# Chunk-wise first loads and products, and the last FFN interleaved with the last head, in a gated cross-attention kernel

## The edit

At the start the keys of head 0 come first, chunk by chunk of the context as it lands (`first_keys`), then the four turns; the first group's values go chunk by chunk of the weights into four banks (`first_values`), interleaved with the queries and scores of head 0. The loads are reordered (wk alone first on ACT's queue; contexts, x, wq, wv on SP's), ScalarE makes a small Copy ahead of its first wait, VectorE subtracts for the first keys' weights, and pieces 2 and 3 are loaded in slot 2. In block 3, the dense tiles of block 2 leave slots s = 17 to 20: tile 0 goes into the last slot, tiles 1 to 3 between and behind the last two attentions, as do parts of the last output products (`output_heads`). The last FFN is split into row and LoRA parts (`dense_rows`, `dense_lora`), interleaved with its turns and lora, and jobs get banks from a table `PLACE` with more banks than two. The sum of the arithmetic is the same.

```diff
 def dense_at(n):
     b, s = divmod(n, H)
-    return (b - 1, DENSE.index(s)) if n < SLOTS and b > 0 and s in DENSE else None
+    if b == BLOCKS - 1:
+        return (b - 1, 0) if n == LAST else None
+    return (b - 1, DENSE.index(s)) if 0 < b < BLOCKS and s in DENSE else None
...
-FIRST_JOBS = [("v", 0, t) for t in range(PB)] + [("turn", LEAD, 0, t) for t in range(PB)]
-LAST_JOBS = ([("o", GROUPS - 1, t) for t in range(PB)] + [("turn", FFN, BLOCKS - 1, t) for t in range(PB)]
-             + [("lora", BLOCKS - 1, p) for p in range(2)] + [("dense", BLOCKS - 1, t) for t in range(PB)])
+FIRST_JOBS = [("turn", LEAD, 0, t) for t in range(PB)] + [("v", 0, t) for t in range(PB)]
+END = BLOCKS - 1
+LAST_JOBS = ([("dense", END - 1, t) for t in range(1, PB)] + [("o", GROUPS - 1, t) for t in range(PB)]
+             + [("turn", FFN, END, 0), ("turn", FFN, END, 1), ("lora", END, 0), ("turn", FFN, END, 2),
+                ("turn", FFN, END, 3), ("dense", END, 0), ("dense", END, 1), ("lora", END, 1), ("dense", END, 2),
+                ("dense", END, 3)])
 ALL_JOBS = FIRST_JOBS + [j for n in range(SLOTS) for j in jobs_in(n)] + LAST_JOBS
 NUMBER = {j: i for i, j in enumerate(ALL_JOBS)}
+PLACE = {j: f"vo{i % 2}" for i, j in enumerate(ALL_JOBS)}
+for _t in range(PB):
+    PLACE["turn", LEAD, 0, _t] = ("s0", "s1", "q", "s0")[_t]
+    PLACE["v", 0, _t] = ("vo0", "vo1", "pv0", "pv1")[_t]
+    PLACE["o", GROUPS - 1, _t] = PLACE["dense", END, _t] = ("q", "k", "s0", "s1")[_t]
+    PLACE["turn", FFN, END, _t] = ("pv0", "pv1", PLACE["dense", END - 1, 2], PLACE["dense", END - 1, 3])[_t]
+for _p in range(2):
+    PLACE["lora", END, _p] = f"pv{_p}"
+FREED = {}
+for _i, _j in enumerate(ALL_JOBS):
+    FREED[_j] = max([i + 1 for i in range(_i) if PLACE[ALL_JOBS[i]] == PLACE[_j]], default=0)
...
             for c in range(2):
                 load(xn[c][:, :], ctxt[c], lead_ct_in[c])
-                load(acc[0][:, c, :], x[c], x_in[c])
             for c in range(2):
                 load(stage[c][:, :], ctxt[2 + c], stage_in[c])
-                load(acc[0][:, 2 + c, :], x[2 + c], x_in[2 + c])
+            for t in range(PB):
+                load(acc[0][:, t, :], x[t], x_in[t])
+            load(flat(raw_q[:, :, :]), wq[0], raw_q_in)
+            for c in range(C):
+                load(acc[1][:, c, :], wv[c], lead_wv_in[c])
...
             bias(0)
+            load(g_in[:, 0:1], g_xattn.to_broadcast([P, 1]), gate_in)
+            load(g_in[:, 1:2], g_ffn.to_broadcast([P, 1]), g1_in)
             bias(1)
+            load(starts_i[:, :], lora_starts.to_broadcast([P, NL + 1]), starts_in)
+            load(lconst[:, :], lora_const, const_in)
             head(1)
             raw_pair(1)
-            piece(2)
-            piece(3)
...
+                if n == 2:
+                    piece(2)
+                    piece(3)
+                elif at:
                     piece(at[0] + 2)
...
+            for t in range(1, PB):
+                store(END - 1, t)
             for t in range(PB):
-                store(BLOCKS - 1, t)
+                store(END, t)
...
+            def first_keys(c):
+                if c == 0:
+                    pe.wait_ge(wk_lo, 1)
+                if c < 2:
+                    pe.wait_ge(lead_ct_lo, c + 1)
                 else:
-                    pe.wait_ge(stage_lo, 8 * b)
+                    pe.wait_ge(stage_lo, c - 1)
+                mm = mm3(pe, k_bank[:, :], parts(k_w, slice(None), c, slice(None)),
+                         parts(ct[0], slice(None), c, slice(None)), c == 0, c == C - 1)
+                if c == C - 1:
+                    mm.then_inc(k_ps, 1)
+
+            def first_values(c):
+                pe.wait_ge(wv_lo, c + 1)
+                for t in range(PB):
+                    mm = mm3(pe, bank_of(("v", 0, t))[:, :], parts(ct[0], slice(None), c, cols(t, P)),
+                             parts(v_w, slice(None), c, slice(None)), c == 0, c == C - 1)
+                    if c == C - 1:
+                        mm.then_inc(vo_ps, 1)
...
+            def output_heads(g, t, heads):
+                for h in heads:
+                    mm = mm3(pe, bank_of(("o", g, t))[:, :], parts(ot[(G * g + h) % OT_BUFS], slice(None), cols(t, P)),
                              parts(o_w, slice(None), h, slice(None)), h == 0, h == G - 1)
-                mm.then_inc(vo_ps, 1)
+                return mm
...
             def dense(b, t):
+                dense_rows(b, t)
+                dense_lora(b, t)
+
+            def dense_rows(b, t):
                 job = ("dense", b, t)
                 if t == 0:
                     pe.wait_ge(stage_lo, 8 * min(b + 1, BLOCKS - 1) + C)
-                wait(pe, vo_free, NUMBER[job] - 1)
+                wait(pe, vo_free, FREED[job])
                 f_w = ct[0 if b == BLOCKS - 1 else b % 2]
                 for c in range(C):
                     mm3(pe, bank_of(job)[:, :], parts(xt[b % 2], slice(None), c, cols(t, P)),
                         parts(f_w, slice(None), c, slice(None)), c == 0, False)
+
+            def dense_lora(b, t):
+                job = ("dense", b, t)
                 pe.wait_ge(lora_lo, 2 * b + t // 2 + 1)
                 mm3(pe, bank_of(job)[:, :], parts(lo_t, slice(None), t // 2, cols(t % 2, P)),
                     parts(b_w, slice(None), slice(None)), False, True).then_inc(vo_ps, 1)
...
             def slot(n):
-                if n > 0:
-                    queries(n)
-                    keys(n)
-                    main_job(n, 0)
-                    main_job(n, 1)
+                queries(n)
+                keys(n)
+                main_job(n, 0)
+                main_job(n, 1)
...
+            for c in range(C):
+                first_keys(c)
             pe.wait_ge(ident_done, 2)
             for t in range(PB):
-                values(0, t)
-            keys(0)
-            for t in range(PB):
                 turn(LEAD, 0, t)
+            first_values(0)
             queries(0)
-            for n in range(SLOTS):
+            first_values(1)
+            scores(0)
+            first_values(2)
+            first_values(3)
+            for n in range(1, SLOTS):
                 slot(n)
+
+            last = GROUPS - 1
+            dense(END - 1, 1)
+            pe.wait_ge(wo_back, 16 * G * (last - FIRST_GROUPS + 1))
+            for t in range(2):
+                pe.wait_ge(ot_lo, SLOTS - 1)
+                output_heads(last, t, range(G - 1))
+            dense(END - 1, 2)
             attention(LAST)
-            for t in range(PB):
-                output(GROUPS - 1, t)
-            for t in range(PB):
-                turn(FFN, BLOCKS - 1, t)
-            for p in range(2):
-                lora_inner(BLOCKS - 1, p)
-            for t in range(PB):
-                dense(BLOCKS - 1, t)
+            dense(END - 1, 3)
+            pe.wait_ge(ot_lo, SLOTS)
+            for t in range(2):
+                output_heads(last, t, range(G - 1, G)).then_inc(vo_ps, 1)
+            pe.wait_ge(score_done, SLOTS)
+            for t in range(2, PB):
+                output_heads(last, t, range(G)).then_inc(vo_ps, 1)
+            turn(FFN, END, 0)
+            turn(FFN, END, 1)
+            pe.wait_ge(vo_free, NUMBER["turn", FFN, END, 0] + 1)
+            dense_rows(END, 0)
+            lora_inner(END, 0)
+            dense_rows(END, 1)
+            turn(FFN, END, 2)
+            turn(FFN, END, 3)
+            dense_lora(END, 0)
+            dense_lora(END, 1)
+            pe.wait_ge(vo_free, NUMBER["turn", FFN, END, 2] + 1)
+            dense_rows(END, 2)
+            lora_inner(END, 1)
+            dense_rows(END, 3)
+            dense_lora(END, 2)
+            dense_lora(END, 3)
...
-            for c in range(C):
-                load(acc[1][:, c, :], wv[c], lead_wv_in[c])
-            load(flat(raw_k[:, :, :]), wk[0], raw_k_in)
-            load(flat(raw_q[:, :, :]), wq[0], raw_q_in)
-            load(g_in[:, 0:1], g_xattn.to_broadcast([P, 1]), gate_in)
-            load(g_in[:, 1:2], g_ffn.to_broadcast([P, 1]), g1_in)
-            load(starts_i[:, :], lora_starts.to_broadcast([P, NL + 1]), starts_in)
-            load(lconst[:, :], lora_const, const_in)
-            for c in range(C):
+            def first_context(c):
                 if c < 2:
                     act.wait_ge(lead_ct_in[c], 16)
                     hi(ct[0][0][:, c, :], xn[c][:, :], lead_ct_hi)
                 else:
                     act.wait_ge(stage_in[c - 2], 16)
                     hi(ct[0][0][:, c, :], stage[c - 2][:, :], stage_hi)
+
+            def first_weights_v(c):
                 act.wait_ge(lead_wv_in[c], 16)
                 hi(v_w[0][:, c, :], acc[1][:, c, :], wv_hi)
+
+            load(flat(raw_k[:, :, :]), wk[0], raw_k_in)
+            act.wait_ge(half_done, 1)
+            act.activation(gate[:, 0:1], minus_half[:, 0:1], ACT.Copy).then_inc(table_done, 1)
             weights_k(0)
+            for c in range(C):
+                first_context(c)
```

(171 more changed lines are left out.)

## What the kernel has to compute

```python
# x: 32 batches x 64 rows x 512; ctx the same shape; 32 heads of 128 (Wq, Wk, Wv: 512 x 4096; Wo: 4096 x 512)
q, k, v = layernorm(x) @ Wq, ctx @ Wk, ctx @ Wv                  # split into heads
probs = softmax(q @ k.T / sqrt(128) + position_bias, masked)     # 64 x 64 for each batch and head
x = x + tanh(g_xattn) * ((probs @ v) @ Wo)
n = layernorm(x)
lora = (n @ A[adapter].T) @ B[adapter].T where the batch has an adapter, else 0     # rank 16
x = x + tanh(g_ffn) * (n @ weight.T + bias + lora)
```

## Where the time went without the edit

| what | value |
|---|---|
| median of 3 runs | 1790.84 us (1790.4 to 1793.89) |
| the profiled execution's own time | 1791.13 us |
| its span in the trace | 1789.5 us |
| PE busy / DVE / ACT / POOL | 97% / 69% / 35% / 34% |
| PE's share of the chain that ended last | 93% |
| PE busy in 0 to 20 us, mean granted clock | 5.29 us, 1.00 |
| PE busy in 20 to 40 us | 16.60 us, 0.94 |
| PE busy in 40 to 60 us | 11.41 us, 0.76 |
| PE busy in 60 to 80 us | 18.25 us, 0.88 |
| PE busy in 1710 to 1730 us | 17.47 us, 1.00 |
| PE busy in 1730 to 1750 us | 8.22 us, 0.51 |
| PE busy in 1750 to 1770 us | 15.54 us, 0.84 |
| PE busy in 1770 to 1790 us | 16.12 us, 0.93 |
| DMA in 0 to 60 us | 11.55 MB, up to about 400 GB/s |

### Its profile

How to read it: one execution, slowest core, us unless ns; L and a number is a source line. 1 busy time by engine, 2 the same in 40 slices (tenths; PEclk the granted TensorE clock), 3 DMA queues, 4 the chain that set the end, 5 groups by cost and what they waited for, 6 DMA issues and landing times.

```text
span 1789.5 us, 25056 instructions
## 1 busy us (share of the span) xinstructions
PE 1734.0 (97%) x8656; PEld 1470.3 (82%) x8656; DVE 1230.5 (69%) x2648; ACT 618.3 (35%) x1224; POOL 615.1 (34%) x812
## 2 busy tenths in 40 slices
PE   5899999999999999999999999999999999999977
PEld 4688888878888888888888888888888888888866
DVE  4677777877776775677767776577767777666663
ACT  3454444444333332233323333233332333223320
POOL 3565656564323322233223322233232322122220
PEclk9899999999999999999999999999999999999988
DMA  4877676866554544545454554455554554445420
GB/s 144 301 251 274 241 277 240 290 248 225 193 188 170 201 154 159 189 166 201 158 187 167 192 178 153 165 191 184 179 173 175 191 174 159 154 159 191 162 95 24
DMA packets 111456, 336.50 MB, mean 188 GB/s; under 512 B 13361, under 2 KB 13489, under 8 KB 111330
## 3 DMA queue, kind: packets, MB, share of 16 engines
q1 hardware_dynamic: 109890, 333.30, 53.1%
q10 hardware_dynamic: 1440, 1.59, 0.3%
HBM read 263.54 MB, written 71.30 MB: 187 GB/s over the span
## 4 chain that ended last, share of the span: by engine, by line
PE 93%; DVE 3%; issue 2%; POOL 1%; ACT 1%; ACTq 0%; DMA 0%; SPq 0%; DVEq 0%
PE vo_bank L275 14%; PE vo_bank L276 14%; PE vo_bank L277 14%; PE q_bank L275 7%; PE q_bank L277 6%; PE q_bank L276 6%; PE k_bank L275 6%; PE k_bank L276 6%; PE k_bank L277 6%; PE pv_two L280 5%; PE s_two L280 5%; PE pv_two L281 2%; PE s_two L281 2%; PE vo_bank L527 1%; DVE score L830 0%
## 5 line engine op out<-in xcount | busy, mean ns | idle before, releaser
L1062 POOL TENSOR_TENSOR score<-score,row_max 128x256 f32<-128x256 f32 x128 | 78.6, 614 | 833.2 <-DVE row_max L835 833.2
L997 POOL TENSOR_TENSOR ot_lo<-attn,ot_hi 128x512 fp32r<-128x512 f32 x128 | 165.3, 1291 | 149.0 <-ACT ot_hi L591 149.0
L275 PE MATMUL vo_bank<-wv,ct_hi 128*128 128x512 f32 x512 | 200.5, 392 | 14.7 <-POOL wv L997 14.7
L275 PE MATMUL q_bank<-xt_hi,wq 128*128 128x512 f32 x512 | 210.2, 411 | 1.4 <-DVE xt_lo L762 1.4
L275 PE MATMUL vo_bank<-wo,ot_hi 128*128 128x512 f32 x512 | 200.4, 391 | 3.7 <-POOL ot_lo L997 3.5
L277 PE MATMUL q_bank<-xt_hi,wq 128*128 128x512 f32 x512 | 202.4, 395 | 0.0
L276 PE MATMUL q_bank<-xt_lo,wq 128*128 128x512 f32 x512 | 201.5, 394 | 0.0
L276 PE MATMUL vo_bank<-wv,ct_hi 128*128 128x512 f32 x512 | 200.2, 391 | 0.0
L277 PE MATMUL vo_bank<-wv,ct_lo 128*128 128x512 f32 x512 | 200.1, 391 | 0.0
L277 PE MATMUL vo_bank<-wo,ot_lo 128*128 128x512 f32 x512 | 200.0, 391 | 0.0
L276 PE MATMUL vo_bank<-wo,ot_hi 128*128 128x512 f32 x512 | 199.9, 390 | 0.0
(11 more groups left out here) (109 smaller groups left out, 3722.5 us busy)
## 6 DMA issues: line engine op xcount, KB each, us to landing
wv<-wv_split SPq DMA_DIRECT2D x96, 512.0 KB, 5.3
wq<-wq_split SPq DMA_DIRECT2D x96, 512.0 KB, 3.3
wk<-wk_split SPq DMA_DIRECT2D x96, 512.0 KB, 3.8
wo<-wo_split SPq DMA_DIRECT2D x96, 512.0 KB, 5.2
raw_bias<-in_pair_bias SPq DMA_DIRECT2D x64, 256.0 KB, 5.7
wq_split<-wq SPq DMA_DIRECT2D x32, 512.0 KB, 2.9
wk_split<-wk SPq DMA_DIRECT2D x32, 512.0 KB, 4.1
wv_split<-wv SPq DMA_DIRECT2D x32, 512.0 KB, 5.8
```

Of the source, the lines that this page charges most:

```text
L275: pe.matmul(to, left[0], right[0], start=first, stop=False)
L997: pool.tensor_tensor(to, src, f32(of), ALU.subtract).then_inc(done, 1)
L1062: pool.tensor_tensor(score[:, :, :], score[:, :, :], row_max[:, :].unsqueeze(2).to_broadcast([P, PB, S]), ALU.subtract).then_inc(shift_don ...
```

## On the chip

The kernel now needs 2.2% less time.

The changed kernel takes 1750.77 us (median of 4 runs, 1750.39 to 1751.64); the kernel before took 1790.62 us in the same comparison. The ratio is 0.9775, 95% interval 0.9758 to 0.9792: 39.9 us faster. The forecast was 1760 us with a range of 1750 to 1770, so the gain of 31 us was put 9 us too small.

A forecast was written before the change was run, and what follows sets the result against it. TensorE was taken to bound the kernel, with time to win only at its two ends: 1790.8 - 13 (start) - 20 (end) = 1757.8 us, called 1760 after taking 2 us off the gain for new VectorE waits; range 1750 to 1770.

The forecast's parts named there:

- The direction and its reason: Whole kernel: faster, chance 0.96, because TensorE is busy nearly the whole middle and idles only at the two ends.
- 16 us of waits: End: of 18.4 us of TensorE waits, 2.5 us stay behind the transposes, so 16 us are won.
- 4 us of clock: End: some 20 matmuls behind the waits took 0.43 us; at 0.2 us less each they give 4 us.
- the four waits counted: End: TensorE's waits of 8.3, 4.1, 3.5 and 2.5 us, together 18.4 us.
- The four tiles of 3.4 us each: Block 3 and end: dense tiles leave TensorE-bound slots, winning 13.8 us there, paid for in waits for pt, ot_lo, scores.
- first matmul earlier: Start: with keys first, the first matmul comes at about 7 us, winning 7 to 8 us of the 14.7 us wait.
- waits around the transposes: Start: a new wait for the transposes, about 4 us, takes back half of the gain from the earlier first matmul.
- waits ahead of the later scores: Start: 5 to 6 of 8.7 us won; values fill head 0's softmax and head 2's weights load earlier.
- matmuls at the higher clock: Start: matmuls running at 0.23 instead of 0.43 us win 4 us.
- The 2 us taken off for VectorE's fixed order: End: new waits where dense additions stand ahead of the last head's steps on VectorE cost 2 us of gain.
- The way to slower: First slots bound by transfers: slot 3 some 18 us later, end giving 13 instead of 20, 1796 us; slower had chance 0.02.
- The 17 MB said to be needed before slot 3: Start, slower case: 17 MB needed before slot 3, coming at 186 GB/s instead of near 400.

## Afterwards

### Why the prediction was right in direction and range, and too small by 9 us

**Main cause.** The kernel is bound by TensorE in its middle, and the change took waits off TensorE at both ends: of 40.5 us of span, 30.1 us are idle time of TensorE (55.5 us before, 25.4 after) and 10.4 us are the same matmuls done in less time, since the granted clock falls behind fewer waits: behind the last head's scores it read 0.55 before and 1.00 after. With the new end alone the kernel took 1767.86 instead of 1790.12 us, so the end is worth 22.3 us and the start 1767.86 - 1750.77 = 17.1. At the end the largest single part is the dense tiles held back: with them put back into their old slots alone, the changed kernel took 1765.12 instead of 1750.77 us, 14.4 us more. With the last FFN in its old order alone it took 7.2 us more. The split output products and the larger table of banks were not tried alone.

**The direction and its reason held.** The forecast said that time can only be won at the two ends, since TensorE is busy in between. From slot 117 to slot 127 both kernels take 127.60 us.

**The end: 16 us of waits and 4 us of clock, 20 in all, were forecast; 23.4 came.** The waits were nearly right: 18.8 us before (18.4 in the four waits counted, 0.4 ahead of the LoRA products), 2.5 after, 16.3 gained. The four tiles of 3.4 us each left slots that were bound by TensorE, which gave 13.6 us as said. The term of the sum that was too small is the clock: 23.4 - 16.3 = 7.1 us, where 4 were forecast. The count of "some 20 matmuls" at 0.43 instead of 0.23 us fits the first dip of the clock: the last scores, the last attention and the last output products together took 18.2 us without their waits before and 13.8 after, 4.4 less. It left out a second dip: between 1762 and 1772 us the granted clock was 0.66, and the last turns and LoRA products, 7.9 us without their waits, took 4.7 after, 3.2 less. About 0.6 us went the other way, as the dense tiles took a little longer in their new places. Filler matmuls in the old waits, with no work moved, bear the clock out as a cause by itself: 1787.23 against 1790.12 us, ratio 0.9985 (0.9976 to 0.9994), with the granted clock at 0.93 instead of 0.55 behind the last scores. With the last FFN in its old order alone the changed kernel took 1757.95 us; in its trace the waits ahead of turns were 3.7 us, and the end lost about as much in slow matmuls as in waits, 2.7 us each.

**The start: 13 us were forecast; 18.2 came by slot 3, 17.1 in the end.** Term by term:

| step | forecast | measured |
|---|---|---|
| first matmul earlier | 7 to 8 | 14.7 - 6.2 = 8.5 |
| waits around the transposes | -4 (new) | (2.0 + 1.4) - (1.3 + 1.4) = 0.7 |
| wait of the first scores for qt_lo | not counted | 1.4 |
| waits ahead of the later scores | 5 to 6 | 8.7 - 5.7 = 3.0 |
| matmuls at the higher clock | 4 | 18.2 - 13.6 = 4.6 (what the waits leave over; the matmuls are the same) |

The step that failed is the new wait of about 4 us for the transposes. The kernel before already had 3.4 us of such waits, behind the values; now they are 2.7. Those of the old trace should have been set against the new ones. It hid an error the other way, at the scores of head 1. The forecast gave them 5 to 6 us because the values fill head 0's softmax and the weights of head 2 load earlier. Both parts are true: with the two LoRA loads put back ahead of those weights the changed kernel took 1759.06 us, with the scores of head 0 behind all values 1759.11 us, each 8.3 more. Up to 1.7 us of each stood in its trace already at the queries of head 0, where the clock was lower; the changed kernel with only the last FFN in its old order shows such a shift too, 1.4 us there and 0.7 by slot 3. But the two chains run side by side, and only the slower one is a wait. In the kernel before it was the load queue, as ScalarE's timeline shows:

```profile
55.56 0.63 ACT L591 ACTIVATE wq<-raw_q 128x512 fp32r<-128x512 f32 x1 [3.74 <-DMA raw_q<-in_wq]
...
57.14 0.58 ACT L591 ACTIVATE kt<-k_bank 128x512 fp32r<-128x512 f32 x1
```

In the changed kernel it is VectorE, which between the value subtractions and the queries of head 1 makes its constants:

```profile
31.37 1.38 DVE L850 TENSOR_TENSOR v_lo<-pv_two,v_hi 128x512 fp32r<-128x512 f32 x2
32.80 0.48 DVE L985 MEMSET stage<- 128x512 f32 x1
...
35.50 1.23 DVE L998 TENSOR_SCALAR seg_j<-lconst,starts_f 128x32 f32<-128x32 f32 x1
...
37.64 0.68 DVE L850 TENSOR_TENSOR qt_lo<-q_bank,qt_hi 128x512 fp32r<-128x512 f32 x1
...
40.21 0.69 DVE L850 TENSOR_TENSOR kt<-k_bank,kt 128x512 fp32r<-128x512 f32 x1
```

The scores start at 41.01, right behind the last of these lines. The 4.9 us of constants stand in this chain, and 4.2 us of wait are left. ScalarE has the high part of the keys ready at 37.52 us:

```profile
36.92 0.60 ACT L669 ACTIVATE kt<-k_bank 128x512 fp32r<-128x512 f32 x1 [0.56 <-PE k_bank L297]
```

VectorE needs 0.69 us behind it, so by an estimate from these lines the scores could not start before 38.2 us, and moving the constants away would win at most 41.0 - 38.2 = 2.8 us of the wait. It was not tried.

**The 2 us taken off for VectorE's fixed order did not come.** The dense additions stand ahead of the last head's steps, yet between the last scores and the end TensorE waits only 2.5 us, 1.5 of them for ot_lo and 1.0 for xt_lo.

**The way to slower, first slots bound by transfers at 186 GB/s, did not come either.** From 20 to 40 us DMA moved 262 GB/s, and slot 3 starts 18.2 us earlier, not later. The 17 MB said to be needed before slot 3 were too many: when slot 3 began, DMA had moved 14.4 MB in the kernel before (198 GB/s over 72.8 us) and 14.1 MB in the changed one (258 GB/s over 54.6 us). The rate was off as well: the first 60 us of the kernel before have a mean of 181 GB/s, 10.9 MB; 186 GB/s and 11.55 MB are those of the first 62 us. An estimate from these figures puts slot 3 at 14.1 to 14.4 MB through 186 GB/s, 76 to 77 us, some 3 to 5 us later than in the kernel before and not 18.

**Between slots 3 and 113, 1.1 us are lost.** The traces show where: in slots 25 and 26 the changed kernel takes 1.4 us more. In both kernels TensorE waits 1.9 us there for acc ahead of a transpose; before, the granted clock stays at 1.00 behind this wait, after, it falls. The window rows of the 4.3 us behind it, before and then after:

```profile
366.70:371.00 4.30, 4.28 (x29) 3.97 (x30) 3.33 (x8) 1.20 (x2) 0.13 (x2) 1.00 0.98 379
348.80:353.00 4.20, 4.18 (x22) 4.10 (x23) 3.17 (x7) 1.03 (x2) 0.02 (x1) 0.60 1.01 396
```

It is not the new start that does this: with the new end alone, and with filler matmuls alone, the clock falls at this place too. Why it falls in one trace and not in another is not shown.

The miss adds up: the start gave 17.1 instead of 13, the end 23.4 instead of 20, and 2 us were taken off for nothing, 4.1 + 3.4 + 2 = 9.5 us, against 1760 - 1750.8 = 9.2.

### What to carry to other kernels

Where one engine is busy nearly all of the time, look at the stretches at the start and the end where it isn't, and fill them with independent work held back from slots that this engine binds. Price such work twice, once by the wait that it fills and once by the clock of the matmuls behind, for every dip of the granted clock and not just the deepest. Before a new wait is entered in the sum, look whether the old trace has the same one at another place. Where several chains end in one wait, price the chain that is second before you count the whole wait as won, and look what else stands in the fixed order of the engine at its end.

### What the runs showed of the hardware that was not expected

**Some small VectorE operations took as long as a GpSimd subtraction that they met.** In the changed kernel the same operation on 128x32 elements took 0.24 us beside an idle GpSimd and 1.23 us beside a subtraction (GpSimd 35.40 for 1.29 us); with the scores of head 0 put later, three in a row took 1.2 us. The normalisations at the start, 0.97 us for two before GpSimd begins subtracting, took 2.89 us for two under it:

```profile
10.97 0.97 DVE L955 TENSOR_SCALAR xn<-acc,mean_var,rstd 128x512 f32<-128x512 f32 x2
12.55 2.89 DVE L955 TENSOR_SCALAR xn<-acc,mean_var,rstd 128x512 f32<-128x512 f32 x2 [0.60 <-POOL rstd L1121]
...
12.48 1.26 POOL L1096 TENSOR_TENSOR wv<-acc,wv 128x512 fp32r<-128x512 f32 x1
13.71 1.44 POOL L1096 TENSOR_TENSOR wq<-raw_q,wq 128x512 fp32r<-128x512 f32 x1
```

SBUF — State Buffer, section "SBUF: two separate sides", of the Trainium skill says that VectorE and GpSimd share a pair of ports as an exclusive lock, held for a whole instruction, where VectorE's operation is in a two-port mode or has two SBUF inputs; the ends that coincide here agree with it. VectorE's subtraction for the keys of head 1, which has one of its inputs in PSUM, kept its 0.69 us (from 40.21 us) beside GpSimd's subtraction of wv. So work that is moved in time on one of the two can grow although nobody waits for the other by semaphore.

**The first matmuls of a run are slow at a recorded clock of 1.00.** In both kernels they come 0.43 us apart although the windows read 1.00: from 14.71 to 20.4 us before, and from 6.18 to 11.4 us after. The keys of head 0 pay that now, in a stretch where TensorE would wait anyway for the transposes. The granted clock of the profile alone would have hidden it; the distance of the matmuls shows it.

**Behind the same wait the clock fell in some traces and not in others.** The wait of 1.9 us in slot 25 stands in all eight traces of this case. Behind it the granted clock fell to 0.50 in six, and in two, the kernel before and the changed kernel with the scores of head 0 put later, it stayed at 1.00. So a difference of 1 to 1.5 us between two traces can be the clock's alone.
